# Softmax exponentials of an attention kernel: 12 of 117 score groups of a unit computed on DVE by a polynomial, the rest on ACT in groups of two banks

**Profile.** The page is one execution under the profiler, slowest core; times in us unless marked ns, Lnnn a source line. Parts: engine busy times, 40 slices in busy tenths (PEclk is TensorE's granted clock), DMA queues, the critical chain, the costliest instruction groups (busy, mean ns, idle before and its releaser), DMA issues.

```text
span 1035.4 us, 14533 instructions
## 1 busy us (share of the span) xinstructions
PE 907.7 (88%) x6195; PEld 202.6 (20%) x6195; DVE 123.1 (12%) x224; ACT 895.7 (87%) x745; POOL 70.5 (7%) x70
## 2 busy tenths in 40 slices
PE   2517999999999999999999999999999999997857
PEld 2302111111111111111111111111111111113547
DVE  5541000010001000100020002000200020002525
ACT  2734999999999999999999999999999999993123
POOL 4650000000000000000000000000000000000135
PEclk8657999999999999999999999999999999998589
DMA  6853550000015200000053000000000000001530
GB/s 185 267 195 77 115 73 8 1 1 1 1 23 63 29 1 1 1 1 1 11 65 39 1 1 1 1 1 1 1 1 1 1 1 1 1 1 38 159 113 16
DMA packets 35495, 38.79 MB, mean 37 GB/s; under 512 B 2838, under 2 KB 32057, under 8 KB 34656
## 3 DMA queue, kind: packets, MB, share of 16 engines
q1 hardware_dynamic: 34560, 36.21, 15.7%
q0 software_dynamic: 864, 1.59, 0.5%
HBM read 27.47 MB, written 10.77 MB: 37 GB/s over the span
## 4 chain that ended last, share of the span: by engine, by line
ACT 61%; issue 19%; PE 12%; DVE 3%; DMA 3%; POOL 2%; POOLq 0%; SPq 0%; ACTq 0%; DVEq 0%
ACT work L800 60%; PE O L600 3%; PE S L574 2%; PE S L767 2%; DMA k_parts<-parts 2%; PE S L776 1%; PE O L616 1%; DVE xn L896 1%; PE O L639 1%; POOL slot_rows L540 1%; POOL parts L502 1%; DVE work L977 1%; DMA qst<-bound_rows 0%; ACT parts L835 0%; DVE rest L915 0%
## 5 line engine op out<-in xcount | busy, mean ns | idle before, releaser
L800 ACT ACTIVATE work<-S 128x1536 f32<-128x1536 f32 x624 | 839.9, 1452 | 30.8 <-PE S L574 29.8
L600 PE MATMUL O<-work,vres 128*9 128x512 f32 x3712 | 486.9, 597 | 0.2 <-ACT work L800 0.2
L574 PE MATMUL S<-qst,kst 51*128 51x512 bf16 x1856 | 372.7, 384 | 42.2 <-ACT work L800 39.4
L574 PEld LDWEIGHTS S<-qst,kst 51*128 51x128 bf16 x1856 | 68.7, 93 | 516.4 <-ACT work L800 501.9
L910 DVE COPY work<-O 128x512 f32<-128x512 f32 x8 | 5.5, 692 | 765.7 <-PE O L600 765.7
L600 PEld LDWEIGHTS O<-work,vres 128*9 128x9 f32 x3712 | 55.0, 88 | 197.0 <-issue 192.9
L525 POOL PARTITION_ALL_REDUCE lall<-lneg x1 | 0.4, 380 | 871.3 <-DVE lneg L985 871.3
L876 ACT ACTIVATE kst<-S,b_now 128x128 f32<-128x128 f32 x60 | 17.2, 369 | 36.3 <-PE S L767 36.3
L915 DVE RECIPROCAL rest<-O 128x512 f32<-128x512 f32 x8 | 26.8, 3347 | 0.0
L544 POOL DMA_INDIRECT out_dram<-vres x15 | 19.7, 1311 | 23.5 <-DVE vres L1114 17.8
L502 POOL TENSOR_TENSOR parts<-rest,parts 128x512 bf16<-128x512 f32 (+1 forms) x17 | 19.3, 1141 | 24.7 <-ACT parts L835 24.5
(11 more groups left out here) (140 smaller groups left out, 255.7 us busy)
## 6 DMA issues: line engine op xcount, KB each, us to landing
kst<-k_parts SPq DMA_DIRECT2D x36, 236.0 KB
work<-in_ctx_dram SPq DMA_DIRECT2D x10, 640.0 KB, 6.7
k_parts<-parts SPq DMA_DIRECT2D x14, 384.0 KB, 5.5
kst<-in_L_ffn_w_dram SPq DMA_DIRECT2D x16, 256.0 KB, 4.7
slot_rows<-blank SPq DMA_DIRECT2D x15, 129.0 KB, 3.7
vres<-slot_rows SPq DMA_DIRECT2D x5, 387.0 KB, 6.2
kst<-k_parts SPq DMA_DIRECT2D x12, 140.0 KB
qst<-q_parts SPq DMA_DIRECT2D x12, 128.0 KB
```

The costliest lines, as they stand in the source:

```text
L574: last = nc.tensor.matmul(S[:, bank, :], kst[r, 2 * (g % 2) + j // 2, t * P:(t + 1) * P], qst[r, 2 * g + j // 2, half * HALF:(half + 1) * ...
L600: last = nc.tensor.matmul(O[32 * j:32 * j + D + 1, half, :], v, probs[:, b % P_BANKS, :], start=(t == 0), stop=(t == NT - 1), tile_positio ...
L800: nc.scalar.activation(probs[:, p0:p0 + count, :], S[:, s0:s0 + count, :], ACT.Exp).then_inc(exp_done, 1)
```

**Timings so far.**

- median of 3 runs: 1036.98 us (1036.98 to 1038.79)
- profiled execution, its time: 1037.22 us
- its span: 1035.4 us
- before the first exponential: 89.2 us
- exponentials (ACT, L800): 89.16 to 939.9 us
- behind them: 95 us
- 240 to 360 us: ACT busy: 118.81 of 120 us
- 240 to 360 us: PE busy: 114.69 of 120 us, granted clock 1.00
- 240 to 360 us: DVE busy: 5.34 of 120 us
- PE scores (L574), 200 to 900 us: idle before: 31.7 us, 31.1 of it ended by ACT
- ACT (L800), 200 to 900 us: idle before: 7.9 us of 700
- chain that ended last: ACT work L800 59.5%, issue 18.7%, PE O L600 3.2%

**Reference program.**

```python
qkv = (x @ w_qkv.T).reshape(B, N, 3, H, D).transpose(2, 0, 3, 1, 4)
k = jnp.concatenate([extra_k, k], axis=2)      # 7428 keys
v = jnp.concatenate([extra_v, v], axis=2)
attn = jnp.einsum('bhnd,bhmd->bhnm', q * scale, k)
attn = jax.nn.softmax(attn, axis=-1)
out = jnp.einsum('bhnm,bhmd->bhnd', attn, v)
return out.transpose(0, 2, 1, 3).reshape(B, N, C) @ w_proj.T + b_proj
```

**Modification.** A group is now two banks, so a unit has 117 groups and the PSUM scores are three slots of two banks. Of the 117, 105 go to ACT (104 of two banks, one of one) and 12 to DVE, which computes the exponential by seven passes of 1024 columns: it scales the scores to an integer (take), splits fraction and exponent, evaluates a polynomial by three multiply-adds in SBUF and multiplies by the power in a fourth. The value rows of those groups are scaled once beforehand, on GpSimd, by the polynomial's leading factor. Value matmuls come four groups behind their scores for ACT's, 24 behind for DVE's. Buffers of the preparation are laid into one scratch region, which the DVE passes use during attention.

```diff
-TAKE = 3
+TAKE = 2
 BANKS = GH * (NT - 1) + 1
 EXPS = (BANKS + TAKE - 1) // TAKE
-S_BANKS, P_BANKS = 6, 15
-S_SLOTS, P_SLOTS = S_BANKS // TAKE, P_BANKS // TAKE
+S_SLOTS, P_SLOTS, Y_SLOTS = 3, 7, 4
 UNITS = 2 * GROUPS
-LAG = 2
-SUMS_AT = 7
+LAG, POLY_LAG, SUMS_AT = 4, 24, 18
+POLY_AT = (2, 11, 26, 35, 44, 53, 62, 71, 80, 89, 98, 107)
+LUT_AT = tuple(e for e in range(EXPS) if e not in POLY_AT)
+LUT_N, POLY_N = len(LUT_AT), len(POLY_AT)
+LUT_SETS, POLY_SETS = (LUT_N + 1) // 2, POLY_N // 2
+LOG2E = 1.4426950408889634
+B0, B1, B2, B3 = 37.67976145513931, 23.053950114241847, 12.310574311297644, -0.15702560426936218
+LEAD = 0.013534167995951817
+FRACTION, ONE, EXPONENT, HALF_RANGE = 0x007FFFFF, 0x3F800000, 0x7F800000, 0x40000000
...
+        scratch = sb("scratch", [P, 14 * BANK])
+        parts = scratch[:, 0:6 * BANK].bitcast(BF16).rearrange("p (n i k) -> p n i k", n=4, i=3)
+        xn = scratch[:, 6 * BANK:8 * BANK].rearrange("p (t c) -> p t c", t=TT)
+        xT = scratch[:, 8 * BANK:10 * BANK]
+        wq_sb = scratch[:, 10 * BANK:10 * BANK + 3 * C].rearrange("p (i c) -> p i c", i=3)
+        wT = scratch[:, 10 * BANK + 3 * C:10 * BANK + 6 * C]
+        wp_sb = scratch[:, 10 * BANK + 6 * C:10 * BANK + 7 * C]
+        wpT_sb = scratch[:, 10 * BANK + 7 * C:10 * BANK + 8 * C]
+        def pair_of(first):
+            return scratch[:, first * BANK:(first + 2) * BANK].rearrange("p (j q) -> p j q", j=2)
+        spare = work[:, 24 * BANK:26 * BANK].rearrange("p (j q) -> p j q", j=2)
+        ybuf = [pair_of(0), pair_of(2), pair_of(4), spare]
+        wbuf = [pair_of(6), pair_of(8)]
+        hbuf = [pair_of(10), pair_of(12)]
+        qsc = scratch[:, 6 * BANK:8 * BANK]
...
+            for e in POLY_AT:
+                rows = vres[:, e // 2, :, :].rearrange("p (g w a) d -> p g w (a d)", w=2, a=2)[:, :, e % 2, :]
+                nc.gpsimd.tensor_scalar(rows, rows, LEAD / 2, None, ALU.mult).then_inc(v_scaled, 1)
...
+            def slot_free(n):
+                u, e = n // EXPS, n % EXPS
+                if e in POLY_AT:
+                    pe.wait_ge(taken, u * POLY_N + poly_number(e) + 1)
+                else:
+                    pe.wait_ge(exp_done, u * LUT_N + lut_number(e) + 1)
             def scores(u, e):
                 g, half, n = u // 2, u % 2, (u0 + u) * EXPS + e
                 if n >= S_SLOTS:
-                    pe.wait_ge(exp_done, n - S_SLOTS + 1)
+                    slot_free(n - S_SLOTS)
...
-                    t, j, bank = b // GH, b % GH, (TAKE * n + b - first) % S_BANKS
+                    t, j, bank = b // GH, b % GH, TAKE * (n % S_SLOTS) + b - first
...
-                last.then_inc(scores_ready, 1)
...
+            def lut_values(u, k):
+                g, slot = u // 2, (u0 + u) * LUT_N + 2 * k
+                if k == 0:
+                    if u >= 2:
+                        pe.wait_ge(linv_done, u0 + u - 1)
+                    elif u == 0 and base == 0:
+                        pe.wait_ge(values_done, CT // STAGE)
+                        pe.wait_ge(pool_step, 8)
+                if k == LUT_SETS - 1:
+                    pe.wait_ge(exp_done, slot + 1)
                     pe.wait_ge(last_values_in, 16 * GH)
-                bank = TAKE * (u0 + u) * EXPS + GH * t
+                    for j in range(GH):
+                        last = accumulate(u, j, vlast[:, g, 32 * j:32 * j + D + 1], probs[:, TAKE * (slot % P_SLOTS), :], False, False)
+                else:
+                    pe.wait_ge(exp_done, slot + 2)
+                    for j in range(GH):
+                        i = 0 if LUT_AT[2 * k] % 2 == j // 2 else 1
+                        last = accumulate(u, j, vres[:, LUT_AT[2 * k + i] // 2, GH * g + j, :],
+                                          probs[:, TAKE * ((slot + i) % P_SLOTS) + j % 2, :], k == 0, False)
+                last.then_inc(probs_used, 1)
+            def poly_values(u, k):
+                g, number = u // 2, (u0 + u) * POLY_N + 2 * k
+                if u == 0 and k == 0:
+                    pe.wait_ge(v_scaled, POLY_N)
+                pe.wait_ge(poly_done, number + 2)
                 for j in range(GH):
-                    if t == NT - 1:
-                        v, b = vlast[:, g, 32 * j:32 * j + D + 1], bank
-                    else:
-                        v, b = vres[:, t, GH * g + j, :], bank + j
-                    last = nc.tensor.matmul(O[32 * j:32 * j + D + 1, half, :], v, probs[:, b % P_BANKS, :],
-                                            start=(t == 0), stop=(t == NT - 1), tile_position=(0, 32 * j))
-                last.then_inc(probs_used, 1)
-            def completed(u, e):
-                if e < 0:
-                    u, e = u - 1, e + EXPS
-                if u >= 0:
-                    for t in range(last_tile(e - 1) if e else 0, last_tile(e)):
-                        pe.wait_ge(exp_done, (u0 + u) * EXPS + e + 1)
-                        values(u, t)
+                    i = 0 if POLY_AT[2 * k] % 2 == j // 2 else 1
+                    last = accumulate(u, j, vres[:, POLY_AT[2 * k + i] // 2, GH * g + j, :],
+                                      ybuf[(number + i) % Y_SLOTS][:, j % 2, :], False, k == POLY_SETS - 1)
+                last.then_inc(poly_used, 1)
+            def values(u, e):
+                for e, before in ((e, u), (e + EXPS, u - 1)):
+                    if not 0 <= before < UNITS:
+                        continue
+                    if e - LAG in LUT_AT and (lut_number(e - LAG) % 2 == 1 or e - LAG == EXPS - 1):
+                        lut_values(before, lut_number(e - LAG) // 2)
+                    if e - POLY_LAG in POLY_AT and poly_number(e - POLY_LAG) % 2 == 1:
+                        poly_values(before, poly_number(e - POLY_LAG) // 2)
             def spread_sums(u):
@@ -619,11 +675,11 @@
             for u in range(UNITS):
                 for e in range(EXPS):
                     scores(u, e)
-                    completed(u, e - LAG)
+                    values(u, e)
                     if e == SUMS_AT and u:
                         spread_sums(u - 1)
-            for e in range(EXPS - LAG, EXPS):
-                completed(UNITS - 1, e)
+            for e in range(POLY_AT[-1] + POLY_LAG - EXPS + 1):
+                values(UNITS, e)
...
         def attention_act(act, base):
             for u in range(UNITS * base, UNITS * (base + 1)):
-                for e in range(EXPS):
-                    n = u * EXPS + e
-                    if n >= P_SLOTS:
-                        before = n - P_SLOTS
-                        act.wait_ge(probs_used, before // EXPS * NT + last_covered(before % EXPS))
-                    act.wait_ge(scores_ready, n + 1)
+                for k, e in enumerate(LUT_AT):
+                    a = u * LUT_N + k
+                    if a >= P_SLOTS:
+                        act.wait_ge(probs_used, (a - P_SLOTS) // LUT_N * LUT_SETS + (a - P_SLOTS) % LUT_N // 2 + 1)
+                    act.wait_ge(scores_ready, a + 1)
                     count = min(TAKE, BANKS - TAKE * e)
-                    s0, p0 = TAKE * n % S_BANKS, TAKE * n % P_BANKS
+                    s0, p0 = TAKE * ((u * EXPS + e) % S_SLOTS), TAKE * (a % P_SLOTS)
                     nc.scalar.activation(probs[:, p0:p0 + count, :], S[:, s0:s0 + count, :], ACT.Exp).then_inc(exp_done, 1)
...
+            def take(d):
+                u, e = d // POLY_N, POLY_AT[d % POLY_N]
+                dve.wait_ge(poly_scores, d + 1)
+                if d >= Y_SLOTS:
+                    dve.wait_ge(poly_used, (d - Y_SLOTS) // 2 + 1)
+                s0 = TAKE * ((u * EXPS + e) % S_SLOTS)
+                nc.vector.tensor_scalar(ybuf[d % Y_SLOTS].bitcast(I32), S[:, s0:s0 + TAKE, :], LOG2E * 2.0 ** 23, -2.0 ** 30,
+                                        ALU.mult, ALU.max).then_inc(taken, 1)
+            def fraction(d):
+                dve.wait_ge(taken, d + 1)
+                if d >= 2:
+                    dve.wait_ge(horner, 3 * (d - 1))
+                nc.vector.tensor_scalar(wbuf[d % 2].bitcast(I32), ybuf[d % Y_SLOTS].bitcast(I32), FRACTION, ONE,
+                                        ALU.bitwise_and, ALU.bitwise_or).then_inc(fraction_done, 1)
+            def power(d):
+                y = ybuf[d % Y_SLOTS].bitcast(I32)
+                dve.wait_ge(fraction_done, d + 1)
+                nc.vector.tensor_scalar(y, y, EXPONENT, HALF_RANGE, ALU.bitwise_and, ALU.bitwise_xor).then_inc(power_done, 1)
+            def horner1(d):
+                w = wbuf[d % 2]
+                dve.wait_ge(fraction_done, d + 1)
+                if d >= 2:
+                    dve.wait_ge(poly_done, d - 1)
+                nc.vector.scalar_tensor_tensor(out=hbuf[d % 2], in0=w, scalar=B3, in1=w, op0=ALU.add, op1=ALU.mult).then_inc(horner, 1)
+            def horner2(d):
+                h = hbuf[d % 2]
+                dve.wait_ge(horner, 3 * d + 1)
```

(114 more changed lines are left out.)

**Estimate beforehand.** ACT's exponentials were taken as the bound, PE close behind. ACT work of 98.3 us plus 1 to 1.5 us for late takes gives 99.6 us a unit; eight save 53 us, a few go back: 988 us, 973 to 1012.

**Effect.** Faster: a run takes 4.0% less time than it did.

The changed kernel takes 994.84 us (993.46 to 997.65, 4 runs) against 1036.98 us (1035.87 to 1038.79, 4 runs) on the same chip: ratio 0.9595, 95% interval 0.9569 to 0.9622. In a later series the same pair gave 994.39 and 1036.82 us, ratio 0.9577 (0.9546 to 0.9608).

The account below looks back on a forecast made before the run.

Parts of the forecast that it names:

- The way and the mechanism: Whole kernel: it gets faster (chance 0.89) because ACT, whose exponentials set the time, has less work per unit.
- The main cause: ACT's work: ACT's exponentials in each unit: work falls from 105.3 to 98.3 us, 7.0 us a unit, 56 us over eight units.
- DVE's load: DVE's seven passes per group: some 7.3 us; with unit's end and waiting, 96 us of ACT's 98.3 us a unit.
- The way to 1067 us: DVE's masks at the other passes' price: 8.5 us per group, 110 us a unit, PE and ACT stopped; slower 0.08.
- Late takes at a unit's end: DVE's takes after a unit's end: late by one or two us, holding a score slot; charged 1 to 1.5 us per unit.
- It fits, and three slots leave room.: PE's matmuls beside ACT's exponentials: four banks cost PE 1.58 us against ACT's 1.88 us, so PE keeps up.
- The sum: Whole kernel: a unit takes 99.6 instead of 106.2 us, eight save 53 us, a few us go back: 988 us.
- the part behind the last exponential: The last unit's end: a few us of the 53 us saved go back there.

**Why the prediction was right, and which term was mis-sized.**

The forecast was 988 us, 973 to 1012; measured 994.84 us. The way and the mechanism held; the gain was 42 us instead of 49.

- **The main cause: ACT's work.** The kernel was bound by ACT's exponentials, and a unit has less of them now: 104 of two banks and one of one bank instead of 77 of three banks and one of two. Forecast 98.3 us of ACT work a unit against 105.3 us; in the trace ACT is busy for 115.8 to 117.1 of 120 us, about 97.8 us of a unit of 100.7 us, where it was 118.8 of 120 us, 105.3 us of a unit of 106.3 us. With the twelve groups given back to ACT and everything else of the change kept, the kernel took 1043.1 us, 1.0061 of the kernel before, where the change itself has 0.9595. DVE's twelve groups bring 48 us, and the regrouping into two banks with its three slots takes 6 us of that back.
- **DVE's load: it fits, as forecast.** Forecast 7.3 us per group, measured 6.87 us from take to take: the multiply-adds take 1.22 us instead of the 1.29 us extrapolated from narrower ones, the masks 0.69 us as forecast. The way to 1067 us, masks at the price of the other passes, was thus closed. With about a quarter of DVE's busy time taken away, by leaving out most of two multiply-adds, the kernel took 987.6 us, no faster than with only the copy of O at the unit's end moved behind four passes (987.9 us).
- **Late takes at a unit's end: there, but smaller.** A take (DVE's first pass, which frees the score slot) that comes late behind DVE's work for the unit's end was charged 1 to 1.5 us a unit. It costs about 0.7 us at each of seven unit ends: with DVE's copy of O moved behind four passes the eight units, from the first to the last exponential, took 4.7 us less.
- **The step that was mis-sized: "It fits, and three slots leave room."** PE's time per four banks was compared with ACT's as an average, and no idle time of ACT was charged to PE. Its average fits: PE is busy for 112.0 of 120 us, less than the 114.7 us before. But its order does not. The value tiles of DVE's groups come directly behind a value tile of ACT's in five of six places, 1.84 us without scores; with the writing of the next pair ACT got nothing for 2.33 us, where the two groups just written lasted it 1.87 us, and it stopped for 0.43 us. In the sixth place three value tiles follow with one pair of scores between each, and ACT stops there too, for 0.39 and 0.27 us. ACT's idle time is 2.9 us a unit, not the 1 to 1.5 us charged. With DVE's value tiles one group earlier and the same matmuls, the kernel took 978.9 us, and the eight units 13.9 us less (805.4 to 791.5 us). Of that 8 to 9 us are the order of the value tiles and some 5 us the late take, which the same shift removed: with the copy of O moved as well the eight units took 792.6 us, and with the copy moved alone 800.8 us. The shift did not help everywhere: three pauses of 0.17 us a unit went, but near the unit's start it made three tiles with a pair between each out of two in a row, and one pause of 0.43 us became two of 0.27 and 0.28 us.
- **The sum.** Forecast unit 99.6 us, measured 100.7 us: 9 us over eight units. ACT's work came out 0.5 us a unit below the forecast and its idle time some 1.6 us above it, so part of the miss was hidden. For the part behind the last exponential the sum has 4 us more; it was 3.3 us longer. The preparation was 2.0 us shorter in this trace and 0.8 us longer in a second one, which is scatter, and it brought the total closer to the forecast by luck.

The masks take 0.69 us for 1024 integer columns, and the take, also of one source but from PSUM, 1.22 us. The Trainium skill, "VectorE: DVE Perf Modes", section "What auto-detection actually checks", says that the engine takes a two-port 2x mode if a single source and the destination are in SBUF, with the sizes of their outermost dimensions both even, or equal. By that rule the masks get it and the take does not; the trace agrees (0.69 against 1.22 us).

**What to carry to other kernels.**

When an engine that bounds the kernel gives work to an idle one, take as its bound the work that it keeps, priced by the instructions that it then runs, and look at the order on the engine that feeds both. With few slots, what counts is not the feeder's average but how much other work it does within a few groups, and a group written for the helper is other work too, as seen from the bound engine. Here two value tiles in a row and the next pair of scores, 2.33 us against 1.87 us of lead, stalled ACT, and so did three tiles with one pair of scores between each. A shift of one group removed the stall where it spread the tiles over more groups, and not where it only turned the first pattern into the second. A chain of waits that moves from the bound engine to its feeder while both have idle time is the sign to look for.

**What the runs showed of the hardware that was not expected.**

Exponentials of two banks follow each other every 0.918 us where scores always wait ready (records of 1517 ns), every 0.93 us in rows where they come just in time (records of 1046 ns), and cost 1.02 us alone between two gaps. A gap thus costs ACT about 0.1 us beyond its idle time; with ten of them a unit, about 1 us a unit. What makes the difference between 0.918 and 0.93 us is not shown; with a quarter of DVE's busy time taken away, sixteen exponentials in a row still took 14.95 us.
